# FFN of an adaLN block: h is transposed in two transfers, high half first, and the down product takes all high-half products before the low-half ones

## The chip, the cores and the metric

One Trainium2 chip, one core. The metric is the device time of one execution in microseconds, the median of several runs.

## The reference, cut to what matters

A block of two parts on x of shape (2, 4096, 512): a gated scan ("attention"), then an FFN on fp4-quantised activations and weights. The change lies in the FFN:

```python
h = _layernorm(x) * (1 + cb) + sb
gate = fp4_linear(h, w_gate); y = fp4_linear(h, w_up)     # 512 -> 1408
x = x + gb * fp4_linear(silu(gate) * y, w_down)           # 1408 -> 512
# fp4_linear(x, w) = quant_dequant(x) @ quant_dequant(w).T, blocks of 16 along the last dim
```

## The kernel before, in words

Each fp32 operand of a product is split into a high and a low fp16 half, and a product is three matmuls per block of 128 of the contraction: high x high, high x low, low x high. The FFN works on 64 tiles (NTA) of 128 tokens; LAST is 63. The hidden dimension F = 1408 is 11 blocks of 128 (KF) and three chunks of 512, 512 and 384 columns (CHUNKS). All tiles of one kind alternate between two buffers, p = i % 2.

The order of the work is written out by hand, one instruction stream per engine, with semaphores between them. For tile i:

- **TensorE** (`tile`, L990): gate_up(i, 0), down(i - 2), gate_up(i, 1), gate_up(i, 2). gate_up (L950) waits for xT_loaded and for the banks it writes (hidden_ready) and does 24 matmuls (L945). down (L958) waits for hT_loaded and gated_ready and does 33 matmuls (L966): per block of 128, the high half of hT with wd_hi and wd_lo, then the low half with wd_hi. The last tile has no down in its place: down(61), down(62) and then down_last (L972, matmuls L978 and L982), which already takes its high products first.
- **VectorE** (`tile`, L1414): hidden(i, 1), hidden(i, 2) (L1249: up times silu(gate), out of the banks), then the fp4 quantisation of h(i) (L1260 to L1309), mixed with that of x(i + 3), with hidden(i + 1, 0) between h_magic and h_round; then x_lo(i + 3) (L1242), gate_out(i - 1) (L1323, needs down(i - 1)) and h_lo(i) (L1315): h minus its high half, in fp16.
- **ScalarE** (`tile`, L814): silu of the chunks (L754), steps (L740, L767), ffn_apply (L733), x_hi (L746) and h_hi(i) (L761), the high half in fp16, as soon as VectorE has written the quantised h (L1309).
- **GpSimd** (`tile`, L645): shifts and scales, the adaLN products (L601, L603), L612, and the residual add (L632).
- **SyncE** issues all transfers in one order. `slot(i, p)` (L468): turn_h(i), turn_x(i + 3), load_normalised(i + 6), store(i - 1), load_residual(i + 1). turn_h (L441) waits for h_lo(i), then until down(i - 2) has left the buffer, and transposes both halves of h_half (22 blocks of 128 columns) into hT in one transfer. turn_x (L433) does the same for x (8 blocks), turn_u (L354) in the first stage (32 blocks). turn_last (L449) transposes the last h in four parts.

The last tile's work on VectorE, last_tile (L1386), and on ScalarE is cut in two parts.

Of the kernel before, what the change touches and what calls it, by code (L numbers as in the profile page):

```python
# [58 lines left out]
def adaln_block_kernel(nc, x, w_qkva, gamma, w_gate, w_up, w_down, c, w_mod, out):  # L59
# [3 lines left out]
    KF = F // P  # L63
# [19 lines left out]
    with ExitStack() as ctx:  # L83
# [3 lines left out]
        def sem(name):  # L87
            return ctx.enter_context(nc.semaphore(name))
# [6 lines left out]
        wd_hi, wd_lo = (t[:, :].rearrange("p (k n) -> p k n", k=KF) for t in wd_flat)  # L95
# [22 lines left out]
        def view(n):  # L118

            used[0] += n  # L120
            assert used[0] <= ARENA, used[0]
            return arena[:, used[0] - n:used[0]]
# [5 lines left out]
        def wait(eng, s, value):  # L128

            if not (isinstance(value, int) and value <= 0):  # L130
                eng.wait_ge(s, value)
# [159 lines left out]
        h = [view(F) for _ in range(2)]  # L291
        x_res = [view(D) for _ in range(2)]
        used[0] = 0
        h_half = [view(F).bitcast(F16).rearrange("p (h d) -> p h d", h=2) for _ in range(2)]
        hT = [view(F).bitcast(F16).rearrange("p (h k t) -> p h k t", h=2, k=KF) for _ in range(2)]
# [11 lines left out]
        g_bank, up_bank, d_bank = [bank[n] for n in (0, 4, 1)], [bank[n] for n in (2, 5, 3)], bank[6:8]  # L307
# [2 lines left out]
        x_res_loaded = [sem(f"x_res_loaded{p}") for p in range(2)]  # L310
        out_stored = [sem(f"out_stored{p}") for p in range(2)]
        xT_loaded = [sem(f"xT_loaded{p}") for p in range(2)]
        hT_loaded = [sem(f"hT_loaded{p}") for p in range(2)]
        last_hi_loaded, last_lo_loaded, last_x2_ready = sem("last_hi_loaded"), sem("last_lo_loaded"), sem("last_x2_ready")
        f_bn_ready, f_mv_ready, f_var_ready = sem("f_bn_ready"), sem("f_mv_ready"), sem("f_var_ready")
        f_rstd_ready, f_mr_ready, f_shift_ready = sem("f_rstd_ready"), sem("f_mr_ready"), sem("f_shift_ready")
# [11 lines left out]
        down_scale_ready, h_hi_ready, h_lo_ready = sem("down_scale_ready"), sem("h_hi_ready"), sem("h_lo_ready")  # L328
        down_ready, gated_ready, x2_ready = sem("down_ready"), sem("gated_ready"), sem("x2_ready")

        with nc.Block() as block:
            @block.sync
            def _(sp):
# [105 lines left out]
                                 transpose=True).then_inc(xT_loaded[p], 16)  # L439

                def turn_h(i, p):  # L441
                    sp.wait_ge(h_lo_ready, i + 1)
                    sp.nop(nofuse=True)
                    wait(sp, down_ready, i - 1)
                    sp.nop(nofuse=True)
                    sp.dma_start(hT[p].rearrange("p h k t -> p (h k) t"), h_half[p].rearrange("p h d -> p (h d)"),
                                 transpose=True).then_inc(hT_loaded[p], 16)

                def turn_last():  # L449

# [17 lines left out]
                def slot(i, p):  # L468

                    static = isinstance(i, int)  # L470
                    if not (static and i < 0):
                        turn_h(i, p)
                    if not (static and i + 3 >= NTA):
                        turn_x(i + 3, 1 - p)
                    if not (static and i + 6 >= NTA):
                        load_normalised(i + 6, p)
                    if not (static and i < 1):
                        store(i - 1, 1 - p)
                    if not (static and i + 1 >= NTA):
                        load_residual(i + 1, 1 - p)  # L480
# [13 lines left out]
                for t in range(NTA - 7, LAST - 1):  # L494
                    slot(t, t % 2)
                turn_h(LAST - 1, 0)
                turn_last()
                store(LAST - 2, 1)
# [168 lines left out]
            def _(act):  # L667
# [48 lines left out]
                for n in range(KD * 3):  # L716
                    if n == 4:
                        apply(0, 0)
                    k, part = n // 3, n % 3
# [37 lines left out]
                def h_hi(i, p, n=0, cut=slice(0, F)):  # L757

                    act.wait_ge(hq_ready, i + 1 + n)
                    wait(act, hT_loaded[p], 8 * (i - p))  # L760
                    act.activation(h_half[p][:, 0, cut], h[p][:, cut], ACT.Copy).then_inc(h_hi_ready, 1)  # L761

                def steps_of_h(i, p, n=0, cut=slice(0, F)):
# [50 lines left out]
                def tile(i, p, b, first, last, b3, b4):  # L814
                    if b == 0 and first:
                        silu(0, 0, 0, 2)
                        steps_of_h(0, 0)
                        ffn_apply(4, 0)
                        silu(1, 1, 0, 0)
                        h_hi(0, 0)  # L820
                        steps_of_x(3, 1)
                        x_hi(3, 1)
                        return
                    if b == B - 1 and last:
                        for n, (c0, c1) in enumerate(H_PARTS):
                            silu(i, p, b, n + 1)
                            steps_of_h(i, p, n, slice(c0, c1))
                        for n, (c0, c1) in enumerate(H_PARTS):
                            h_hi(i, p, n, slice(c0, c1))
                        return  # L830
                    silu(i, p, b, 1)
                    silu(i, p, b, 2)
                    if b3 is not None:
                        steps_of_x(i + 3, 1 - p)
                    steps_of_h(i, p)
                    if not (b == B - 1 and last):
                        silu(i + 1, 1 - p, b + last, 0)
                    if b4 is not None:
                        ffn_apply(i + 4, p)
                    if b3 is not None:  # L840
                        x_hi(i + 3, 1 - p)
                    h_hi(i, p)
# [4 lines left out]
            def _(pe):  # L847
# [18 lines left out]
                for n in range(KD * 3):  # L866
                    k, part = n // 3, n % 3
                    if n >= 4:
                        pe.wait_ge(wq_split, n - 3)
                    for m in range(CH):  # L870
                        last = pe.transpose(bank[4 + n % 4][:, m * P:(m + 1) * P],
                                            wq_nat[:, part * CH + m, k * P:(k + 1) * P], ident[:, :])
# [4 lines left out]
                for m in range(CH):  # L877
                    for k in range(KD):
                        last = pe.matmul(bank[3][:, m * B:(m + 1) * B], wmod[:, 2, k, m * P:(m + 1) * P], silu_c[:, k, :],
                                         start=(k == 0), stop=(k == KD - 1))  # L880
# [77 lines left out]
                def down(i, p):  # L958
                    if isinstance(i, int) and i == 0:
                        pe.wait_ge(x1_ready, NJ * NGA)  # L960
                    wait(pe, hT_loaded[p], 8 * (i - p) + 16)
                    wait(pe, gated_ready, i - 1)
                    m = 0
                    for k in range(KF):
                        for half, wt in ((0, wd_hi), (0, wd_lo), (1, wd_hi)):
                            last = pe.matmul(d_bank[p][:, :], hT[p][:, half, k, :], wt[:, k, :],  # L966
                                             start=(m == 0), stop=(m == 3 * KF - 1))
                            m += 1
                    last.then_inc(down_ready, 1)


# [18 lines left out]
                def tile(i, p, b, first, last, b3, b4):  # L990
                    gate_up(i, p, 0)
                    if isinstance(i, int) and i == 0:
                        turn_mix(NGA - 1, 1, (0, 1))
                    if not (isinstance(i, int) and (i < 2 or i == LAST)):
                        down(i - 2, p)
                    gate_up(i, p, 1)
                    if isinstance(i, int) and i == 0:
                        turn_mix(NGA - 1, 1, (2, 3))
                    gate_up(i, p, 2)

                tiles(pe, tile)
                down(LAST - 2, 1)
                down(LAST - 1, 0)
                down_last()

            @block.vector
            def _(dve):
# [68 lines left out]
                for n in range(KD * 3):  # L1076
                    k, part = n // 3, n % 3
# [234 lines left out]

                def h_lo(i, p, n=0, cut=WHOLE):
                    dve.wait_ge(h_hi_ready, i + 1 + n)
                    dve.tensor_tensor(h_half[p][:, 1, cut], h[p][:, cut], h_half[p][:, 0, cut],  # L1315
                                      ALU.subtract).then_inc(h_lo_ready, 1)

# [68 lines left out]
                def last_tile():  # L1386

                    at = [(n, slice(c0, c1)) for n, (c0, c1) in enumerate(H_PARTS)]
                    for n, cut in at:
                        hidden(LAST, 1, B - 1, n + 1)  # L1390
                        h_max(LAST, 1, n, cut)
                        h_scale(LAST, 1, n, cut)
                        h_recip(LAST, 1, n, cut)
                        if cut.stop == F:
                            h_largest(LAST, 1, n)
                            h_power(LAST, 1)
                        h_y(LAST, 1, n, cut)
                    for n, cut in at:
                        h_magic(LAST, 1, n, cut)
                        h_round(LAST, 1, n, cut)  # L1400
                    for n, cut in at:
                        h_quantised(LAST, 1, n, cut)
                    gate_out(LAST - 2, 1, B - 1)
                    for n, cut in at:
                        h_lo(LAST, 1, n, cut)
# [101 lines left out]
```

## Time and profile before

| | |
|---|---|
| median of 3 runs | 2003.8 us (2003.11 to 2004.44) |
| the profiled execution | 2004.49 us |
| its span | 2002.4 us |
| mean granted clock of TensorE | 0.987 |
| TensorE matmuls busy | 1940.2 us, 97% of the span |
| VectorE, GpSimd, ScalarE busy | 1709.6, 1213.2, 628.3 us |
| FFN stage | from about 620 us to the end |
| matmuls of gate and up (L945) x4608 | 361 ns mean, down (L966) x2079: 379 ns |

Matmuls overlap, so a mean duration is longer than the distance from one start to the next. In the timeline, a bracket behind a row is the idle time of the engine before it and what ended it; SPq is the queue of SyncE, on which the row's duration is the time for which the issue holds the queue. "DMA to landing" is the time from the start of the issue to the semaphore.

### The profile page before, as it was taken

To read this page: it belongs to the slowest core of one execution; us is meant where nothing else is said; L and a number is where in the kernel's file an instruction comes from. 1 tells how busy PE (TensorE), PEld (TensorE's weight loads), DVE (VectorE), ACT (ScalarE), POOL (GpSimd) and SP (SyncE) were. 2 spreads that over 40 slices of the span, in tenths; PEclk is the share of its full clock that TensorE was granted. 3 is DMA by queue.
4 is the path that set the end of the run, shared out by engine and by line. 5 is a ranking of instruction groups with operands and counts; after the bars stand their busy time and mean duration, and the time that the engine had idled before them with its cause. 6 is when DMAs were issued, how large, how long until landed. Compare 5 with 4: busy or idle time off the path is not lost.

```text
span 2002.4 us, 27116 instructions
## 1 busy us (share of the span) xinstructions
PE 1940.2 (97%) x9401; PEld 931.3 (47%) x9401; DVE 1709.6 (85%) x2089; ACT 628.3 (31%) x880; POOL 1213.2 (61%) x1082
## 2 busy tenths in 40 slices
PE   4979999999999999999999999999999999999998
PEld 2334444444444444444444444444444444444443
DVE  4677878787878999999999999999999999999985
ACT  2223343433332333233233233323322322332321
POOL 2346464646444676676676676676676676776731
PEclk7989999999999999999999999999999999999999
DMA  6846656575743433433433433433433333333333
GB/s 248 290 118 160 174 150 168 149 176 150 177 102 104 95 74 72 102 73 74 103 71 76 100 71 79 99 72 81 97 71 83 94 71 85 92 71 86 85 64 73
DMA packets 417964, 219.27 MB, mean 110 GB/s; under 512 B 356310, under 2 KB 356322, under 8 KB 417900
## 3 DMA queue, kind: packets, MB, share of 16 engines
q1 hardware_dynamic: 417900, 218.44, 43.9%
q8 instruction: 38, 0.62, 0.1%
q14 instruction: 26, 0.21, 0.0%
HBM read 96.48 MB, written 33.57 MB: 65 GB/s over the span
## 4 chain that ended last, share of the span: by engine, by line
PE 85%; DVE 6%; DMA 3%; issue 2%; POOL 2%; ACT 1%; SPq 0%; DVEq 0%; POOLq 0%; ACTq 0%
PE bank L945 42%; PE bank L966 21%; PE bank L892 19%; DMA arena<-arena 3%; PE bank L917 1%; DMA arena<-in_L_attn_W_qkva_dram 1%; DVE arena L1031 1%; PE bank L858 1%; POOL arena L537 1%; POOL arena L535 1%; DVE small L1092 0%; DVE bn L1020 0%; DVE arena L1140 0%; PE bank L978 0%; DVE arena L1302 0%
## 5 line engine op out<-in xcount | busy, mean ns | idle before, releaser
L945 PE MATMUL bank<-wgu_hi,arena 128*128 128x512 f16 (+1 forms) x3072 | 869.3, 361 | 2.0 <-DVE arena L1249 2.0
L945 PE MATMUL bank<-wgu_lo,arena 128*128 128x512 f16 (+1 forms) x1536 | 555.0, 361 | 0.0
L892 PE MATMUL bank<-arena,wq_hi 128*128 128x512 f16 x1536 | 459.8, 381 | 17.9 <-DMA arena<-arena 9.0
L945 PEld LDWEIGHTS bank<-wgu_hi,arena 128*128 128x128 f16 x3072 | 300.6, 98 | 309.9 <-issue 2.3
L966 PE MATMUL bank<-wd_hi,arena 128*128 128x512 f16 x1386 | 422.3, 379 | 4.2 <-DMA arena<-arena 4.2
L892 PE MATMUL bank<-arena,wq_lo 128*128 128x512 f16 x768 | 292.4, 381 | 0.0
L966 PE MATMUL bank<-wd_lo,arena 128*128 128x512 f16 x693 | 262.6, 379 | 0.0
L892 PEld LDWEIGHTS bank<-arena,wq_hi 128*128 128x128 f16 x1536 | 150.1, 98 | 196.8 <-issue 14.7
L945 PEld LDWEIGHTS bank<-wgu_lo,arena 128*128 128x128 f16 x1536 | 150.3, 98 | 153.7
L966 PEld LDWEIGHTS bank<-wd_hi,arena 128*128 128x128 f16 x1386 | 135.6, 98 | 168.4 <-DMA arena<-arena 2.9
L1249 DVE SCALAR_TENSOR_TENSOR arena<-bank,small,arena 128x512 f32<-128x512 f32 (+1 forms) x192 | 134.1, 699 | 91.7 <-PE bank L945 85.7
L632 POOL TENSOR_TENSOR arena<-arena 128x512 f32<-128x512 f32 x63 | 153.1, 2431 | 92.5 <-DVE arena L1323 92.5
L590 POOL TENSOR_TENSOR arena<-arena,ln_eps 128x1 f32<-128x1 f32 x64 | 12.1, 190 | 302.3 <-DVE arena L1202 302.3
L740 ACT ACTIVATE arena<-arena 128x512 bf16<-128x512 f32 x64 | 40.3, 630 | 420.2 <-DVE arena L1224 420.2
L601 POOL TENSOR_TENSOR arena<-arena,one_cb 128x512 f32<-128x512 f32 x64 | 163.1, 2548 | 4.6 <-ACT arena L733 4.6
L1309 DVE TENSOR_TENSOR arena<-arena 128x1408 f32<-128x1408 f32 (+1 forms) x65 | 160.0, 2463 | 2.2
L603 POOL TENSOR_TENSOR arena<-arena,sbb 128x512 f32<-128x512 f32 x64 | 156.3, 2443 | 5.0
L754 ACT ACTIVATE arena<-bank,small 128x512 f32<-128x512 f32 (+1 forms) x192 | 122.6, 640 | 115.7 <-PE bank L945 115.7
L761 ACT ACTIVATE arena<-arena 128x1408 f16<-128x1408 f32 (+1 forms) x65 | 88.2, 1359 | 220.8 <-DVE arena L1309 220.8
L1302 DVE SCALAR_TENSOR_TENSOR arena<-arena 128x1408 f32<-128x1408 bf16 (+1 forms) x65 | 142.7, 2195 | 0.1
L1140 DVE TENSOR_TENSOR_SCAN arena<-arena,bank 128x512 f32<-128x512 f32 x64 | 81.0, 1266 | 66.7 <-ACT arena L698 50.5
L892 PEld LDWEIGHTS bank<-arena,wq_lo 128*128 128x128 f16 x768 | 75.4, 98 | 91.7 <-issue 1.9
(136 smaller groups left out, 2653.1 us busy)
## 6 DMA issues: line engine op xcount, KB each, us to landing
arena<-in_L_attn_x_dram SPq DMA_DIRECT2D x32, 1024.0 KB, 5.4
arena<-x_scratch SPq DMA_DIRECT2D x128, 256.0 KB, 3.1
x_scratch<-arena SPq DMA_DIRECT2D x16, 1024.0 KB, 4.4
out_dram<-arena SPq DMA_DIRECT2D x64, 256.0 KB, 3.1
arena<-in_L_wmod_dram SPq DMA_DIRECT2D x6, 1024.0 KB, 8.7
arena<-in_L_attn_W_qkva_dram SPq DMA_DIRECT2D x1, 3072.0 KB, 15.2
wgu_hi<-in_L_ffn_w_gate_dram SPq DMA_DIRECT2D x1, 2816.0 KB, 13.4
wgu_lo<-in_L_ffn_w_up_dram SPq DMA_DIRECT2D x1, 2816.0 KB, 10.4
```

The lines of the kernel that those rows point to most:

```text
L601: pool.tensor_tensor(xn[p], xn[p], one_cb[:, b, :], ALU.mult).then_inc(f_cb_ready, 1)
L603: pool.tensor_tensor(xn[p], xn[p], sbb[:, b, :], ALU.add).then_inc(f_adaln_ready, 1)
L632: pool.tensor_tensor(gated[p], gated[p], x_res[p], ALU.add).then_inc(x2_ready, 1)
L754: act.activation(h[p][:, at:at + w], g_bank[n][:, 0:w], ACT.Silu, scale=col("gate_scale", B)[:, b:b + 1]).then_inc(silu_gate_ready, 1)
L761: act.activation(h_half[p][:, 0, cut], h[p][:, cut], ACT.Copy).then_inc(h_hi_ready, 1)
L892: last = pe.matmul(dst[m % 2][:, :].rearrange("p (j t) -> p j t", j=NJ), w[:, k, at], uT[p][:, half, :, k, :], start=(n == 0), stop=(n == ...
L945: last = pe.matmul(dst[n][:, 0:w], xT[p][:, half, k, :], wt[:, k, cut], start=(m == 0), stop=(m == 3 * KD - 1))
L966: last = pe.matmul(d_bank[p][:, :], hT[p][:, half, k, :], wt[:, k, :], start=(m == 0), stop=(m == 3 * KF - 1))
L1140: dve.tensor_tensor_scan(state[m], decay[m % 2], kv_bank[m % 2][:, :], 0.0 if first else state[m][:, GT - 1:GT], ALU.mult, ALU.add).then_i ...
L1249: dve.scalar_tensor_tensor(h[p][:, at:at + w], up_bank[n][:, 0:w], col("up_scale", B)[:, b:b + 1], h[p][:, at:at + w], ALU.mult, ALU.mult) ...
L1302: dve.scalar_tensor_tensor(h[p][:, cut], step_h[:, cut], MAGIC, t_h[:, cut], ALU.max, ALU.subtract).then_inc(hq_grid_ready, 1)
L1309: dve.tensor_tensor(blocks(h[p][:, cut]), blocks(h[p][:, cut]), sn_h[p][:, nb].unsqueeze(2).broadcast_to([P, nb.stop - nb.start, BLOCK]), ...
```

## The change

The transpose of h becomes two transfers, each with a semaphore of its own: the high half after h_hi, the low half after h_lo. Down waits for the high half, does its 22 products, waits for the low half and does its 11. ScalarE's h_hi waits for the high transfer of the tile two before, and VectorE's h_lo, which had no such wait, for the low one. The wait for the buffer (down_ready) comes ahead of both. down_last, turn_last and the rest stay.

```diff
-        hT_loaded = [sem(f"hT_loaded{p}") for p in range(2)]
+        hT_hi_loaded, hT_lo_loaded = ([sem(f"hT_{n}_loaded{p}") for p in range(2)] for n in ("hi", "lo"))
...
                 def turn_h(i, p):
-                    sp.wait_ge(h_lo_ready, i + 1)
-                    sp.nop(nofuse=True)
                     wait(sp, down_ready, i - 1)
                     sp.nop(nofuse=True)
-                    sp.dma_start(hT[p].rearrange("p h k t -> p (h k) t"), h_half[p].rearrange("p h d -> p (h d)"),
-                                 transpose=True).then_inc(hT_loaded[p], 16)
+                    for half, done, loaded in ((0, h_hi_ready, hT_hi_loaded[p]), (1, h_lo_ready, hT_lo_loaded[p])):
+                        sp.wait_ge(done, i + 1)
+                        sp.nop(nofuse=True)
+                        sp.dma_start(hT[p][:, half], h_half[p][:, half], transpose=True).then_inc(loaded, 16)
...
                 def h_hi(i, p, n=0, cut=slice(0, F)):
-                    wait(act, hT_loaded[p], 8 * (i - p))
+                    wait(act, hT_hi_loaded[p], 8 * (i - p))
...
                 def down(i, p):
-                    wait(pe, hT_loaded[p], 8 * (i - p) + 16)
+                    wait(pe, hT_hi_loaded[p], 8 * (i - p) + 16)
                     wait(pe, gated_ready, i - 1)
-                    m = 0
                     for k in range(KF):
-                        for half, wt in ((0, wd_hi), (0, wd_lo), (1, wd_hi)):
-                            last = pe.matmul(d_bank[p][:, :], hT[p][:, half, k, :], wt[:, k, :],
-                                             start=(m == 0), stop=(m == 3 * KF - 1))
-                            m += 1
+                        for wt in (wd_hi, wd_lo):
+                            pe.matmul(d_bank[p][:, :], hT[p][:, 0, k, :], wt[:, k, :],
+                                      start=(k == 0 and wt is wd_hi), stop=False)
+                    wait(pe, hT_lo_loaded[p], 8 * (i - p) + 16)
+                    for k in range(KF):
+                        last = pe.matmul(d_bank[p][:, :], hT[p][:, 1, k, :], wd_hi[:, k, :],
+                                         start=False, stop=(k == KF - 1))
                     last.then_inc(down_ready, 1)
...
                 def h_lo(i, p, n=0, cut=WHOLE):
                     dve.wait_ge(h_hi_ready, i + 1 + n)
+                    wait(dve, hT_lo_loaded[p], 8 * (i - p))
```

## Rows read from the trace of the kernel before

**Rows 1.** Windows: us; busy us of PE, PEld, DVE, ACT, POOL; clock, DMA share, GB/s.

```profile
640.00:700.00 60.00, 53.79 (x267) 25.72 (x265) 56.17 (x72) 18.20 (x24) 39.94 (x34) 1.00 0.36 81
653.00:672.00 19.00, 18.11 (x90) 8.84 (x91) 18.78 (x24) 6.34 (x8) 13.32 (x12) 1.00 0.17 44
700.00:1900.00 1200.00, 1200.00 (x5894) 576.51 (x5893) 1110.64 (x1347) 362.69 (x450) 831.07 (x675) 1.00 0.37 83
1984.00:1996.00 12.00, 7.58 (x26) 2.83 (x25) 3.27 (x5) 1.29 (x2) 3.88 (x3) 0.72 0.54 128
```

**Rows 2.** Waits of TensorE's matmuls from 600 us to the end.

```profile
PE bank L978 <- DMA arena<-arena: 4.4, 1, 4.4
PE bank L966 <- DMA arena<-arena: 4.2, 2, 2.4
PE bank L945 <- DVE arena L1249: 2.0, 1, 2.0
```

**Rows 3.** Chain of waits in order of time: start, us, what.

```profile
699.42 7.12 PE bank L966 x33
...
1955.91 0.63 DVE arena L1249
...
1988.73 7.19 PE bank L978 x22
1995.93 2.39 PE bank L982 x11
```

**Rows 4.** Timeline of TensorE: start, duration, line.

```profile
651.71 0.38 PE L945 MATMUL bank<-wgu_hi,arena 128*128 128x512 f16 x1
653.89 0.38 PE L966 MATMUL bank<-wd_hi,arena 128*128 128x512 f16 x1 [1.80 <-DMA arena<-arena]
...
675.06 0.38 PE L945 MATMUL bank<-wgu_hi,arena 128*128 128x512 f16 x1
677.87 0.39 PE L966 MATMUL bank<-wd_hi,arena 128*128 128x512 f16 x1 [2.43 <-DMA arena<-arena]
...
1319.35 0.38 PE L966 MATMUL bank<-wd_hi,arena 128*128 128x512 f16 x1
```

**Rows 5.** Timeline of ScalarE: h_hi of tiles 0, 1 and 2.

```profile
644.29 1.38 ACT L761 ACTIVATE arena<-arena 128x1408 f16<-128x1408 f32 x1 [0.22 <-DVE arena L1309]
...
668.58 1.38 ACT L761 ACTIVATE arena<-arena 128x1408 f16<-128x1408 f32 x1 [3.46 <-DVE arena L1309]
...
688.49 1.38 ACT L761 ACTIVATE arena<-arena 128x1408 f16<-128x1408 f32 x1 [3.46 <-DVE arena L1309]
```

**Rows 6.** Timeline of VectorE: h_lo(0), hidden(2, 0), h_lo(1).

```profile
646.53 2.02 DVE L1315 TENSOR_TENSOR arena<-arena 128x1408 f16<-128x1408 f32 x1
...
663.00 0.74 DVE L1249 SCALAR_TENSOR_TENSOR arena<-bank,small,arena 128x512 f32<-128x512 f32 x1
...
670.82 1.61 DVE L1315 TENSOR_TENSOR arena<-arena 128x1408 f16<-128x1408 f32 x1
```

**Rows 7.** Timeline of SyncE's queue: transposes of h (L446) and x (L438).

```profile
672.50 3.39 SPq L446 DMA_TRANSPOSE arena<-arena  x1
...
1312.61 3.31 SPq L446 DMA_TRANSPOSE arena<-arena  x1
1316.25 1.23 SPq L438 DMA_TRANSPOSE arena<-arena  x1
```

**Rows 8.** Lines L438 (x), L446 (h), L358 (u), in this order: landing.

```profile
DMA to landing us min/median/max: 3.0/3.1/3.9
...
DMA to landing us min/median/max: 5.1/5.3/6.7
...
DMA to landing us min/median/max: 6.7/6.7/8.2
```

**Rows 9.** Groups by form, 700 to 1900 us: busy, mean ns, idle before.

```profile
L1249 DVE SCALAR_TENSOR_TENSOR arena<-bank,small,arena 128x384 f32<-128x384 f32 x56 | 34.6, 617 | 75.0 <-PE bank L945 75.0
```

**Rows 10.** Waits of SyncE's queue: total us, times, longest.

```profile
SPq L443 <- DVE arena L1315: 902.3, 63, 17.4
```

## The prediction

> **What bounds the kernel now.** I read the busy table by stage first. From 700 to 1900 us TensorE is busy for the whole stretch; it lacks time only in the ramp of the FFN, 6.2 us between 640 and 700, and at the very end [rows 1]. A change that adds and removes no product can win nothing in the middle, so the question is only which idle time it reaches.
>
> TensorE's waits from 600 us on name it: 4.4 us at L978, 4.2 us in two waits at the down product of L966, both on the transpose of h, and 2.0 us at L945 on VectorE [rows 2]. The wait at L978 is down_last, which the diff leaves alone, and hidden (L1249) is not moved. Reach: the two waits at L966. They are down(0) and down(1). The timeline gives their true size, since the end of a matmul is modelled long. A down product of 33 matmuls takes 7.12 us, a pitch of 0.216 [rows 3]. The last matmul before the first stall starts at 651.71, so the next could start at 651.93 and starts at 653.89: **1.96 us**. Before the second it starts at 675.06, so 675.28 against 677.87: **2.59 us** [rows 4]. Together 4.55 us is the ceiling.
>
> **The change part by part.**
>
> *The early half.* In the profile of before, SyncE issues the whole transpose 0.07 us after h_lo, which ends at 648.55 for tile 0; h_lo(1) ends at 672.43 and the issue is at 672.50 [rows 6, 7]. ScalarE's h_hi had ended at 645.67 (644.29 + 1.38) and 669.96 (668.58 + 1.38) [rows 5]. The high transfers go out at about 645.73 and 670.02.
>
> *How long half a transfer takes.* No row has 11 blocks of 128 columns. x has 8: SyncE is held 1.23 us and it lands 3.1 us after issue; h has 22: 3.31 and 5.3; u has 32 and lands after 6.7 [rows 7, 8]. Between x and h that is 0.149 us held and 0.157 us of landing per block, so 11 blocks hold SyncE 1.68 us and land after 3.1 + 3 x 0.157 = **3.57 us**. Bounds: 3.1 (it can hardly beat 8 blocks) and 5.3 (it saves nothing by being half). I take 3.57, since three sizes lie near one line (u adds 0.14 per block to h). The Trainium skill (DMA: Bandwidth & Descriptors, Rules for kernel authors) speaks against splitting: many small transfers should be coalesced. In rows, two halves in series take some 7.1 us where one takes 5.3; but the first 3.6 of them start 2.5 us earlier and the rest lies under 22 products. By figures of the same page (about 2.0 us fixed, fitted there for DMAs from GpSimd, in the anatomy of one DMA; 261 GB/s for a transpose, among the latency facts) half of h, 0.36 MB, would be an estimated 3.4 us and the gain 0.2 us more; the whole h would be 4.8, where the trace has 5.3, so the rows are used.
>
> *down(0).* High half lands at 645.73 + 3.57 = 649.3, before TensorE is ready at 651.93: the 1.96 us go entirely. The low half, issued at 648.62, lands at 652.2; it is wanted after 22 products, 651.93 + 4.75 = 656.7.
>
> *down(1).* TensorE is now ready at 675.28 - 1.96 = 673.32. The chain of VectorE that makes h(1) does not start sooner: between 653 and 672 it is busy for 18.8 of 19.0 us [rows 1], and what it reads of TensorE was done long before. So the high half lands at 670.02 + 3.57 = 673.59, plus 0.05 for the wake: start 673.64, where it was 677.87. **Gain 4.23 us**; 0.3 us of the stall stay. The low half, issued 672.50, lands 676.1, wanted at 673.64 + 4.75 = 678.4.
>
> *Is it kept?* down(2) began at 699.42 without a wait [rows 2, 3]; it is due at 695.19. Its high half: h_hi(2) ends at 689.87 (688.49 + 1.38) [rows 5], lands 693.5. That is early enough by 1.7 us. Other inputs that TensorE meets earlier: hidden(2,0), done by 663.7 [rows 6], is wanted at gate_up(3,0), about 668.4 (one gate_up(3,0) of 24 x 0.216 = 5.2 before 673.6); hidden(3,0) comes a tile later, 683.6, and is wanted at gate_up(4,0), 690.0; the transposed x of tile 4 goes out 3.6 us after h(1), as in any tile [rows 7], and lands by 679.2 for the same 690.0. VectorE and ScalarE repeat their tile in 19.9 us when nothing holds them (668.58 to 688.49 [rows 5]) and TensorE needs 21.4 (29 tiles from 699.42 to 1319.35 [rows 3, 4]); in the steady part VectorE waits 75.0/56 = 1.34 us a tile for TensorE's third gate and up product [rows 9]. It catches up 4.2 us in some three tiles and then keeps its place behind TensorE.
>
> *Steady state.* There down(i) needs nothing: the whole transpose, issued at 1312.61, lands at 1317.9, and the product begins at 1319.35 [rows 4, 7, 8]. A slack of 1.4 us becomes over 5. Worth zero.
>
> *The queues.* SyncE waits 902 us in 63 waits at L443 [rows 10], so one more wait and one more issue per tile find it idle. The low half leaves it at 1312.61 + 1.68 = 1314.3, not 1315.9, so turn_x, the load, the store and the residual behind it go earlier, never later; they feed work with slack. VectorE's new wait in h_lo is for a transfer of two tiles ago: some 0.05 us, covered by the 1.34. ScalarE's wait is only renamed. The order of the 33 products changes, not their number or shapes. The wait between the 22nd and the 23rd is the very construct of down_last: its 22 high products run from 1988.73 to 1995.92 and the low ones go on at 1995.93, no gap [rows 3]. Zero.
>
> *The tail.* The chain of waits goes from TensorE to VectorE at 1955.91 (hidden of tile 62) and stays off TensorE until 1988.73 [rows 3]; from there the end is the old chain, moved as a block. Its one soft spot is the clock: after the last stall the granted clock is below full (a mean of 0.72 from 1984 to 1996 [rows 1]), and the 22 high products take 7.19 us [rows 3] instead of 22 x 0.216 = 4.75: about half of them ran at 1.2 GHz, half at 2.4. If after the shift the clock returns sooner or later, the end moves by at most 2.4 either way. In the ramp the stalls left the clock at 1.00 [rows 1], so nothing is won there.
>
> **Sum.** The profiled execution took 2004.49 us (span 2002.4, 2.1 around it): 2004.49 - 4.23 = 2000.3. The median of the runs is 0.7 below that execution: **1999.6 us**. About 0.2% (4.0 us) is what can be told from no change here, and this forecast stands on that line.
>
> **The rivals.**
> A. *Half a transfer is not faster.* If landing is mostly fixed for h's shape and the half takes 5.3 us, down(0) is still served in time (651.0), but down(1) starts at 675.37: gain 2.5, 2001.3. Against it: the line through 8, 22 and 32 blocks. For it: single landings of x reach 3.9 [rows 8]. 12%.
> B. *Hidden anyway, given back.* The 4.2 us are lost to another wait: VectorE is 94% busy in the ramp (56.2 of 60 us [rows 1]), and if gate_up or a down product then waits for it, the end stays at 2003.8. Against: the margins of 1.7 to 7 us above. 6%.
> C. *Slower: the wait in the middle of the product.* If weights can't be loaded ahead across it, one load of 98 ns (576.5 us over 5893 [rows 1]) is exposed in 63 products: + 6.2 us, 2003.8 - 4.2 + 6.2 = 2005.8. It decides from 4.2/63 = 67 ns a tile on. Against: the tail [rows 3], where the same construct shows no gap, though once only and with a satisfied wait on a constant; here it is on a register. 4%.
> D. *More:* the tail's clock returns sooner: up to 1997.3. 4%.
> The forecast, a gain of 3.6 to 4.8, has 74%.
>
> **How the numbers follow.** In the main case about seven in ten lie past 4.0 us: 0.52, with D 0.56 for faster. A, B, the rest of the main case and half of C make 0.39 for the same; 0.05 is left for slower. The range: main case 1999.0 to 2000.2, out to A (2001.3) and a run's scatter (2003.11 to 2004.44 before, so 0.7), and down for part of D: 1998.3 to 2002.2.
>
> **What would show it.** After: L966's waits fall from 4.2 to under 0.5 us; down(0) starts near 651.9 and down(1) near 673.6; SyncE shows two transposes of 1.7 us per tile, the first 2.5 us ahead of the other; landing about 3.6; 700 to 1900 unchanged at full. A landing near 5 shows A; L945 waiting for L1249 anew shows B; a pitch over 0.22 between the 22nd and 23rd product of a tile, or a tile period over 21.4, shows C. I would be wrong if the ramp's VectorE chain itself moved, or if the tail did not move as a block.

## The result, and the profile after

Seven runs of the changed kernel have a median of 1998.31 us (1996.01 to 2002.34), seven of the kernel before 2003.80 (2002.58 to 2005.08): a ratio of 0.9977, 95% interval 0.9967 to 0.9986. The change is faster by 0.23%. (The ratio and its interval are worked out from all the runs of the submission; it is not the quotient of the two medians, from which it differs by up to 0.1% here and below.) The profiled execution took 2000.46 us, with a span of 1998.3 (2002.4 before).

The profile first, in the order of the prediction. The windows of the changed kernel, columns as in [rows 1]:

```profile
640.00:700.00 60.00, 57.92 (x286) 27.74 (x285) 57.53 (x73) 18.73 (x25) 41.38 (x35) 1.00 0.40 87
653.00:672.00 19.00, 19.00 (x96) 9.20 (x95) 18.78 (x23) 6.34 (x8) 13.56 (x12) 1.00 0.29 53
700.00:1900.00 1200.00, 1200.00 (x5894) 576.52 (x5892) 1113.55 (x1349) 364.02 (x452) 834.02 (x678) 1.00 0.36 83
1984.00:1996.00 12.00, 10.05 (x33) 3.85 (x33) 1.44 (x2) 0.00 (x0) 0.41 (x1) 0.76 0.37 97
```

TensorE's idle time in the ramp falls from 6.2 to 2.1 us. The steady part is as it was: busy throughout, the same number of products. TensorE's waits from 600 us to the end (total, times, longest):

```profile
PE bank L980 <- DMA arena<-arena: 4.4, 1, 4.4
PE bank L945 <- DVE arena L1251: 2.0, 1, 2.0
```

Against [rows 2] the 4.2 us at the down product are gone from the list (a start late by 0.24 us is left at down(1)), and the other two waits stay (L980 and L1251 are the old L978 and L1249). Then the first high product of down(0), down(1) and down(2) in TensorE's timeline, and the queue of SyncE around h(1):

```profile
651.68 0.38 PE L965 MATMUL bank<-wd_hi,arena 128*128 128x512 f16 x1
...
673.31 0.39 PE L965 MATMUL bank<-wd_hi,arena 128*128 128x512 f16 x1
...
694.71 0.38 PE L965 MATMUL bank<-wd_hi,arena 128*128 128x512 f16 x1
```

```profile
669.79 3.85 SPq L447 DMA_TRANSPOSE arena<-arena  x2
673.79 1.42 SPq L438 DMA_TRANSPOSE arena<-arena  x1
```

A row of x2 is both transfers of a tile, with the wait between them. The line of the two transfers of h (x126) gives their landing:

```profile
DMA to landing us min/median/max: 3.5/3.6/4.7
```

The first issue for h(1) comes at 669.79 instead of 672.50 [rows 7]. Transposes of x follow it at 673.79. To leave the first stage out (it ended 0.24 us sooner in this execution), I count from the start of gate_up(2,0), where the wait at L945 ends [rows 2]: 646.75 before, 646.51 after. down(1) comes 31.12 us behind it before (677.87, [rows 4]) and 26.80 after; down(2), whose first matmul starts at 699.26 before, 52.51 and 48.20. **The ramp is 4.31 us shorter.** The chain of waits at the end:

```profile
1951.36 0.63 DVE arena L1251
...
1984.19 7.67 PE bank L980 x22
1991.86 2.39 PE bank L984 x11
```

VectorE takes up the tail at 1951.36, not 1955.91 [rows 3]: 4.55 us sooner, which is 4.31 + 0.24, so nothing was lost or won in sixty tiles. The 22 high products of down_last took 7.67 us instead of 7.19, and 0.48 go back. The spans differ by 4.1; the medians of the runs differ by 5.5. That last 1.4 us is not clear of the noise: the interval of the ratio is a gain of 2.8 to 6.6 us, and 4.1 lies in it. It was the open question of the experiments all the same, together with a scatter of 6 us where the first runs of before had shown 1.3.

### The profile page after: what moved, and what is told of

Read it like the earlier page. It is cut to its first block, busy times and chain, and to the rows that moved or that the text cites. A ratio compares the mean times of both kernels' runs of the same rounds, so it can differ in the third digit from the quotient of the medians.

```text
span 1998.3 us, 27281 instructions
## 1 busy us (share of the span) xinstructions
PE 1940.0 (97%) x9401; PEld 931.5 (47%) x9401; DVE 1710.8 (86%) x2089; ACT 628.3 (31%) x880; POOL 1212.9 (61%) x1082
## 4 chain that ended last, share of the span: by engine, by line
PE 84%; DVE 6%; DMA 3%; POOL 3%; issue 2%; ACT 1%; SPq 0%; DVEq 0%; POOLq 0%; ACTq 0%
PE bank L945 43%; PE bank L892 18%; PE bank L965 14%; PE bank L969 7%; DMA arena<-arena 2%; PE bank L917 1%; POOL arena L535 1%; POOL arena L537 1%; DMA arena<-in_L_attn_W_qkva_dram 1%; DVE arena L1033 1%; PE bank L858 1%; DVE bn L1022 0%; DVE arena L1142 0%; DVE small L1094 0%; PE bank L980 0%
## 5 line engine op out<-in xcount | busy, mean ns | idle before, releaser
L945 PE MATMUL bank<-wgu_hi,arena 128*128 128x512 f16 (+1 forms) x3072 | 869.3, 361 | 2.0 <-DVE arena L1251 2.0
L945 PE MATMUL bank<-wgu_lo,arena 128*128 128x512 f16 (+1 forms) x1536 | 555.0, 361 | 0.0
L945 PEld LDWEIGHTS bank<-wgu_hi,arena 128*128 128x128 f16 x3072 | 300.6, 98 | 309.9 <-issue 2.4
L945 PEld LDWEIGHTS bank<-wgu_lo,arena 128*128 128x128 f16 x1536 | 150.3, 98 | 153.7
L1251 DVE SCALAR_TENSOR_TENSOR arena<-bank,small,arena 128x512 f32<-128x512 f32 (+1 forms) x192 | 134.1, 701 | 87.2 <-PE bank L945 81.3
```

The source lines that it names most:

```text
L945: last = pe.matmul(dst[n][:, 0:w], xT[p][:, half, k, :], wt[:, k, cut], start=(m == 0), stop=(m == 3 * KD - 1))
L1251: dve.scalar_tensor_tensor(h[p][:, at:at + w], up_bank[n][:, 0:w], col("up_scale", B)[:, b:b + 1], h[p][:, at:at + w], ALU.mult, ALU.mult) ...
```

## The experiments

All times are medians in us; "ratio" is to the kernel before in the same submission, with its 95% interval. The last two columns are from the one profiled execution: from the start of gate_up(2,0) to that of down(2), and the mean granted clock of 640 to 700.

| run | median (range), n | ratio | ramp | clock |
|---|---|---|---|---|
| the change, first measurement | 1998.3 (1996.0 to 2002.3), 7 | 0.9977 (0.9967 to 0.9986) | 48.2 | 1.00 |
| e1_change_again | 1996.3 (1995.4 to 2000.7), 8 | 0.9972 (0.9961 to 0.9982) | 49.6 | 0.97 |
| e2_two_transfers_old_order | 2003.3 (1997.6 to 2005.6), 11 | 0.9995 (0.9984 to 1.0006) | 52.6 | 0.97 |
| e3_order_only | 2003.9 (2001.4 to 2004.9), 11 | 0.9999 (0.9990 to 1.0008) | 52.6 | 1.00 |
| e4_high_held | 2002.6 (1999.1 to 2004.6), 11 | 0.9995 (0.9986 to 1.0004) | 52.5 | 0.97 |
| e5_early_for_two_tiles | 1997.9 (1995.8 to 2001.7), 9 | 0.9977 (0.9967 to 0.9987) | 49.6 | 0.97 |
| e6_early_from_tile_2 | 1999.8 (1998.1 to 2004.5), 11 | 0.9991 (0.9982 to 1.0000) | 52.5 | 0.97 |
| e7_fill_ramp_stalls | 2000.3 (1999.3 to 2004.9), 11 | 0.9993 (0.9984 to 1.0002) | 52.5 | 1.00 |
| e8_change_with_fills | 1997.7 (1993.8 to 1998.0), 5 | 0.9966 (0.9952 to 0.9979) | 48.2 | 1.00 |
| e9_before_look_1, e11_before_look_2 | 2004.2 and 2004.3, 1 each | | 52.6, 52.4 | 1.00 |
| e10_down_later | 2000.7 (1998.4 to 2003.9), 11 | 0.9990 (0.9981 to 0.9999) | 51.2 | 1.00 |
| e12_fill_start_too | 1993.3 (1991.7 to 1994.6), 5 | 0.9956 (0.9943 to 0.9970) | 48.2 | 1.00 |

**The parts of the change, one by one.** e1 is the changed kernel again.

> The changed kernel once more, on one chip with the runs below. Theory (ramp only): the gain is the two stalls of down(0) and down(1), 4.3 us, and the rest of the first measurement's 5.5 us is scatter of the end, where the clock comes back at no fixed place: median 4 to 5 us under the kernel before. Rival (more than the ramp): something in the steady part or in the order of the products adds 1 to 1.5 us, so 5.5 us again.

By the medians it is 7.5 us under the kernel before (2003.8 in this submission), by the ratio 5.6 (3.6 to 7.8). That is more than either theory had, but the interval holds 4.3 as well as 5.5, so it decides nothing between them.

```diff
 # e2: the change, but in down
                     wait(pe, hT_hi_loaded[p], 8 * (i - p) + 16)
+                    wait(pe, hT_lo_loaded[p], 8 * (i - p) + 16)
...
-                        for wt in (wd_hi, wd_lo):
+                        for half, wt in ((0, wd_hi), (0, wd_lo), (1, wd_hi)):
```

> Two transfers as in the change, but down waits for both at its start and takes its products in the old order. Theory: a half lands 3.6 us after issue instead of 5.3, so the low half, issued after h_lo, lets down(1) start at about 676.1 on the clock of the kernel before (677.9 there): gain 1.8 us, most of it from the shorter last transfer. Rival (the early high half is all): without the new order nothing is won, gain 0.

```diff
 # e3: the kernel before; only the loops of down are those of the change
-                        for half, wt in ((0, wd_hi), (0, wd_lo), (1, wd_hi)):
+                        for wt in (wd_hi, wd_lo):
...
+                    for k in range(KF):
+                        last = pe.matmul(d_bank[p][:, :], hT[p][:, 1, k, :], wd_hi[:, k, :],
```

> The kernel before with the new order of the 33 products and nothing else; one transfer after h_lo. Theory: 0 (within 0.3 us in the profile, both stalls at L966 as before, 4.2 us). Rival (the order itself helps or costs at each tile): 63 times some 20 ns, so 1 us or more to either side.

```diff
 # e4, in turn_h
-                    for half, done, loaded in ((0, h_hi_ready, hT_hi_loaded[p]), (1, h_lo_ready, hT_lo_loaded[p])):
+                    for half, done, loaded in ((0, h_lo_ready, hT_hi_loaded[p]), (1, h_lo_ready, hT_lo_loaded[p])):
```

> The change, but the high transfer too is held until h_lo is done; the low one goes right behind it. Theory: the high half is issued at 672.5 on the clock of the kernel before and lands at 676.1, the low half lands under the 22 products: gain 1.8 us, as for two transfers in the old order, and 2.5 us less than the change. Rival (two transfers one behind the other take as long as one): the high half is no faster than the whole, gain 0 to 0.5.

The order alone is worth nothing that shows: e3 measures 0.9999, its steady part has the same 5894 products in 1200 us, and its waits show the old stalls:

```profile
PE bank L965 <- DMA arena<-arena: 4.3, 2, 2.5
```

e2 and e4 were to win 1.8 us each, and 1.6 and 1.7 of the 31.12 us to down(1) did go: it comes 29.52 us behind gate_up(2,0) in e2 (645.11 to 674.63) and 29.41 in e4 (643.67 to 673.08). So half a transfer is indeed quicker than a whole one. But at down(2) nothing is left of it, 52.6 and 52.5. The timeline of TensorE in e2 shows where it went in that execution:

```profile
674.63 0.38 PE L967 MATMUL bank<-wd_hi,arena 128*128 128x512 f16 x1 [2.43 <-DMA arena<-arena]
674.85 0.50 PE L967 MATMUL bank<-wd_lo,arena 128*128 128x512 f16 x1
675.14 1.06 PE L967 MATMUL bank<-wd_hi,arena 128*128 128x512 f16 x2
675.99 0.63 PE L967 MATMUL bank<-wd_lo,arena 128*128 128x512 f16 x1
676.42 1.06 PE L967 MATMUL bank<-wd_hi,arena 128*128 128x512 f16 x2
...
678.47 0.38 PE L967 MATMUL bank<-wd_lo,arena 128*128 128x512 f16 x1
```

Behind a stall of 2.4 us the products start, from the third on, 0.43 us apart, the pitch of 1.2 GHz, until 678; then 0.216 again. Its window, and one of e4:

```profile
675.00:680.00 5.00, 5.00 (x18) 1.92 (x16) 4.85 (x12) 2.29 (x3) 4.48 (x7) 0.66 0.52 160
```

```profile
670.00:680.00 10.00, 7.75 (x29) 3.04 (x28) 9.82 (x19) 3.29 (x4) 6.41 (x9) 0.83 0.76 177
```

In both, down(2) comes 23.07 or 23.08 us behind down(1) instead of 21.39: the stall cost its length and 1.7 us more. The Trainium skill (TensorE: Matmul & The Clock Gate, Loop structure matters more than you think) warns of this form, a DMA wait ahead of products that then run cold; the trace agrees, already with 2.4 us of idle time, in this execution though not in every one (e3 and the kernel before have the same stall and no drop).

**Which tiles.** e5 has the early high transfer for tiles 0 and 1 alone, e6 for all others.

```diff
 # e5 (e6: the two branches exchanged)
-                        sp.wait_ge(done, i + 1)
+                        sp.wait_ge(done if isinstance(i, int) and i < 2 else h_lo_ready, i + 1)
```

> The change for tiles 0 and 1 alone; from tile 2 on the high transfer is held until h_lo. Theory (only down(0) and down(1) count): all of the gain. Median 4.3 to 6 us under the kernel before; from the start of gate_up(2,0) to the start of down(2) 48.2 us as in the changed kernel (52.5 before), where no clock drop falls into it. Rival (the steady part adds): 1 us or more is missing against the change.

> The other half: early high transfers from tile 2 on, both transfers held until h_lo for tiles 0 and 1. Theory: no more than e4_high_held, which measured 0 to 1.2 us of gain; down(1) starts where the low half lets it, and 1.8 us at most are won there, less 1.7 where the clock drops behind the stall. Rival (the steady part counts): 2 us or more of gain beyond e4.

e5 has the whole gain, 0.9977 as the change. e6 measures 0.9991, which its interval does not tell from e4's 0.9995, with 52.5 us of ramp. 61 of the 63 early transfers are worth nothing that these runs can show. In the profiles of e1 and e5 the clock fell too, behind the stall that the change leaves, at gate_up(2,0):

```profile
640.00:650.00 10.00, 8.13 (x30) 3.40 (x31) 8.04 (x9) 3.11 (x5) 4.75 (x4) 0.83 0.49 94
```

down(0) starts 6.87 us behind gate_up(2,0) there (641.87 to 648.74) instead of 5.17; hence 49.6 and not 48.2.

**The clock, alone.** e7 makes nothing ready sooner; it keeps TensorE busy where it would wait. The added products go to banks that nothing reads before they are overwritten.

```diff
 # e7: the kernel before
+                    if n == 0 and isinstance(i, int) and i == 2:     # gate_up(2, 0)
+                        pe.wait_ge(x1_ready, NJ * NGA)
+                        for _ in range(8):
+                            pe.matmul(d_bank[0][:, :], wd_hi[:, 0, 0:P], wd_hi[:, 1, :], start=True, stop=True)
...
+                    if isinstance(i, int) and i < 2:                 # down(i)
+                        for _ in range((8, 11)[i]):
+                            pe.matmul(d_bank[p][:, :], wd_hi[:, 0, 0:P], wd_hi[:, 1, :], start=True, stop=True)
 # e8: the change, with the first of these, and ahead of down_last:
+                    pe.wait_ge(hidden_ready, NC * LAST + 1)
+                    for _ in range(20):
+                        pe.matmul(g_bank[0][:, :], wd_hi[:, 0, 0:P], wd_hi[:, 1, :], start=True, stop=True)
```

> The kernel before, but TensorE does 8 unneeded products ahead of gate_up(2,0), 8 ahead of down(0) and 11 ahead of down(1), into a bank that is overwritten, where it would sit idle; nothing is ready earlier. Theory (a stall in the ramp costs its length, and in some executions 1.7 us more, as the clock drops behind it, seen at 675 to 680 us in e2 and e4): the profile has the same places as before, 31.1 us from gate_up(2,0) to down(1), clock 1.00 from 640 to 700; the median is 0 to 1.5 us lower. Rival (the clock in the ramp never costs the kernel before): 0, within 0.5.

> The changed kernel with such fills at the two waits that are left: 8 products ahead of gate_up(2,0) and 20 ahead of down_last, where TensorE sits idle for 2.0 and 4.4 us. Theory: no wait gets shorter, but down_last's 22 high products run at the full clock, 4.75 us instead of 6.2 to 7.7, and no drop follows gate_up(2,0): 1.5 to 3 us under the changed kernel, 7 to 9 under the kernel before. Rival (the clock returns by itself whatever was done before): 22 products still 6 to 7.7 us, no gain over the change.

e7's ramp is as long as before, 52.5 us, and its 11 times fall in two groups: seven from 1999.3 to 2000.6, with a mean granted clock of 0.990 or 0.991, and four from 2004.1 to 2004.9, with 0.987 or 0.988. Its median is 2.3 us under that of the kernel before beside it (2002.6), but the interval of the ratio reaches 1.0002. That fits a drop that the kernel before suffers in some executions, and does not prove it. For the tail, e8's chain of waits shows it:

```profile
1984.17 4.92 PE bank L987 x22
1989.09 2.39 PE bank L991 x11
```

The wait ends where it did (1984.17 against 1984.19), but the 22 products take 4.92 us instead of 7.67: 2.8 us, for 20 products that compute nothing. The rival, that the clock returns by itself whatever ran before, is out. In the runs this is not told apart from the noise, and the expectation was missed: e8 was to be 7 to 9 us under the kernel before and is 5.0 by the medians (2002.6 beside it), and e5, without fills, has 1997.9 in the same submission.

**Where the groups come from.** Two more profiles of the kernel before were to show its other group.

> The kernel before, unchanged, for one more profile. The times of its runs fall in groups, about 2001.7 with a granted clock of 0.988 to 0.989, about 2004 with 0.987, and a few at 2007. Theory: TensorE comes through the start, 30 to 60 us, at a mean clock of either 0.54 or some 0.7, and reaches gate_up(2,0) near 646.5 or 3 to 5 us sooner; where it is sooner, a drop of the clock follows one of the ramp's three stalls and takes 1.7 us back. So either gate_up(2,0) at 646 and 52.5 us from there to down(2), or at 642 to 643 and 54.2. Rival: the groups come from the end (7.2 or 6.2 us for the 22 high products) and the ramp is 52.5 in all.

> The kernel before once more, for the other group of e9_before_look_1 if it falls so; the same two cases: gate_up(2,0) near 646 and 52.5 us to down(2), or at 642 to 643 and 54.2.

Both fell into the same group as the first, gate_up(2,0) at 646.3 and 646.5, a clock of 0.54 from 30 to 60 us, no drop in the ramp; so they tell nothing of the other group. The other kernels fill the gap: windows 30 to 60 of e9 and, in the next fence, of e1.

```profile
30.00:60.00 30.00, 20.82 (x74) 14.00 (x73) 11.58 (x22) 13.08 (x24) 13.67 (x17) 0.54 0.64 217
```

```profile
30.00:60.00 30.00, 20.45 (x84) 11.45 (x83) 12.10 (x23) 13.09 (x24) 13.67 (x17) 0.74 0.66 213
```

The profiles of e1, e4, e5 and e10 have a clock of 0.69 to 0.74 there and reach gate_up(2,0) at 641.6 to 643.7; the others (e12 apart) have 0.53 to 0.60 and reach it at 645.1 to 646.8. The code of the start is the same in all of them. TensorE's timeline shows where the time goes, first in the first profile of the changed kernel (a clock of 0.54 from 30 to 60 us), then in e1, which is the same kernel:

```profile
46.14 6.83 PE L879 MATMUL bank<-silu_c,arena 128*128 128x2 f32 x32
52.89 12.91 PE L858 MATMUL bank<-arena,silu_c 128*2 128x512 f32 x24
```

```profile
45.62 3.75 PE L879 MATMUL bank<-silu_c,arena 128*128 128x2 f32 x32
49.31 12.13 PE L858 MATMUL bank<-arena,silu_c 128*2 128x512 f32 x24
```

These 32 products, some 46 us in, take 6.8 us in every profile with the slow start and 3.8 to 4.0 in the four with the quick one. With the 24 behind them they end at 65.80 and at 61.44: of these 4.4 us, e1 had 0.5 before them. e12 adds to e8 nine products ahead of each of two waits of 9.2 to 9.6 us that TensorE has just before them:

```diff
                 for n in range(KD * 3):
+                    if n in (4, 8):
+                        for _ in range(9):
+                            pe.matmul(bank[2][:, :], ident[:, :], wq_nat[:, 0, :], start=True, stop=True)
```

> e8_change_with_fills, and 9 unneeded fp32 products (128 x 512, into a bank not yet in use) ahead of the second and of the third four groups of transposes of W_qkva, where TensorE sits idle for 9.6 us each (L871). Theory (the groups of times come from the clock of the start, 30 to 60 us): the granted clock there rises from 0.54 to 0.74 towards 1, gate_up(2,0) starts at 640 to 643 in every execution instead of at 642 or 646.5, and the times lie within 2 us of each other, near the lowest of e8, 1994 or less. Rival 1 (the groups have another origin): a spread of 4 us or more stays. Rival 2: the filling products end later than what they wait for, and the start gets longer; then all times rise together.

```profile
0.00:30.00 30.00, 19.32 (x56) 7.15 (x57) 13.31 (x21) 3.88 (x6) 1.24 (x12) 1.00 0.87 311
30.00:60.00 30.00, 29.16 (x102) 13.11 (x102) 12.27 (x23) 12.81 (x24) 13.68 (x17) 0.89 0.68 227
```

The clock of the start rises to 0.89, the 32 products take 3.7 us (e8: 6.8), and gate_up(2,0) starts at 640.5, where e8 has it at 646.5. e12 differs from e8 in nothing but the start, and all its five runs have a mean granted clock of 0.995 to 0.997 (e8: 0.988 to 0.991), so the clock of the start is shown to be worth several us. The times lie within 2.9 us, 1991.7 to 1994.6; I had expected within 2, near or under 1994. (Five runs of e8 lie within 4.2, so the spread alone says little.) At 0.9956 of the kernel before (0.9943 to 0.9970) e12 has the lowest ratio of all, though the interval overlaps e8's.

**Another way to the same stall.** e10 leaves the transfers alone and takes down(0) and down(1) one gate_up later.

```diff
 # e10: the kernel before, in TensorE's tile
-                    if not (isinstance(i, int) and (i < 2 or i == LAST)):
+                    early = not (isinstance(i, int) and (i < 4 or i == LAST))
+                    if early:
                         down(i - 2, p)
                     gate_up(i, p, 1)
+                    if isinstance(i, int) and i in (2, 3):
+                        down(i - 2, p)
```

> The kernel before with one transfer and the old order of products, but for tiles 0 and 1 down comes one gate_up later on TensorE (behind gate_up(2,1) and gate_up(3,1)). Theory: the wait for hT(0) and hT(1) is hidden by 5.2 us of products, so the 4.2 us at L966 go with no second transfer; in their place gate_up(2,1) waits 1.1 us for hidden(1,1), which VectorE ends at about 653.1: gain 3 to 3.5 us in the ramp. Rival (VectorE sets the ramp): down later makes gate_out or a later down late, and less than 2 us are won.

```profile
642.05 0.38 PE L945 MATMUL bank<-wgu_hi,arena 128*128 128x512 f16 x1 [1.48 <-DVE arena L1252]
648.53 0.39 PE L945 MATMUL bank<-wgu_hi,arena 128*128 128x512 f16 x1 [1.15 <-DVE arena L1252]
693.23 0.39 PE L966 MATMUL bank<-wd_hi,arena 128*128 128x512 f16 x1 [1.76 <-DMA arena<-arena]
```

These are all of TensorE's waits from 640 to 700. The 1.15 us for hidden(1,1) came as computed, and both old stalls are gone; but down(2) now waits 1.76 us, and only 1.3 us of the ramp are won (51.2). I had not followed h(2): VectorE makes it no sooner, its whole transfer lands when it did, and it had had only a little to spare. The rival was right. It also shows what the early half does for the change beyond the two stalls: its transfer goes out 2.5 us earlier and takes 1.7 us less, so down(2) can be served some 4.2 us sooner as well.

## Why the prediction was right, and where it fell short

- *The number.* The gain in the profile, 4.3 us, lies in the main case of 3.6 to 4.8; the gain of the medians, 5.5, lies outside it. The median of 1998.31 is at the very edge of the range, which began at 1998.3, and e1's 1996.3 is below it. The low end was there for rival D, a tail whose clock returns sooner, and in the profile the tail was slower. So the mechanism was right, and that the median fell inside is in part luck.
- *The bound and its reach.* Right. Only the two waits at L966 were in reach, the order of the products costs and gives nothing (e3), and the steady part is worth nothing (e5, e6; 1200 of 1200 us busy).
- *Half a transfer.* Computed 3.57 us to landing from three sizes, measured 3.6, least 3.5. By the Trainium skill (DMA: Bandwidth & Descriptors, Anatomy of one DMA and Latency and other measured facts), in the two figures used in the prediction, 3.4 was the estimate; the row differs by 0.2. SyncE was held 1.39 us in the median by one transfer, not 1.68; as its queue has room, that hung on nothing. By the Trainium skill (DMA: Bandwidth & Descriptors, Rules for kernel authors), many small transfers should become one large one, as under 64 KB they are mostly overhead. Here a half is 0.36 MB, and that rule did not decide: the two halves are ready 2.5 us apart, and the second lies under products.
- *down(0) and down(1).* Computed 1.96 + 2.27 = 4.23 us; measured 4.31. down(1) was to start at 673.64 on the clock of before; it did at 673.55 (673.31 + 0.24). The 695.19 for down(2) was counted from the chain's 699.42; by the timeline's 699.26 it was due at 695.03, and it came at 694.95 (694.71 + 0.24).
- *Kept.* Right: VectorE's idle time for the third product from 700 us on fell from 75.0 [rows 9] to 72.0 us, and the 1.35 us that it had waited just before, at 694, are gone: it caught up 4.3 us. TensorE met no new wait. Rivals A and B are out. So is C: the low products follow the 22 without a gap, 651.68 + 22 x 0.216 = 656.43, and the first low product of down(0) starts at 656.43.
- *The tail as a block.* Right to 0.01 us up to down_last; there the clock took 0.48 us back, within the stated 2.4.
- *The step that fell short* is the sentence that in the ramp the stalls left the clock at 1.00, "so nothing is won there". It was read from one execution. In the profiles of e2, e4 and e6 the clock fell behind the stall of down(1), and took 1.7 us. The change removes that stall, but leaves the one at gate_up(2,0), behind which the clock fell in e1 and e5. No profile of the kernel before shows a drop in the ramp, so what the change wins by it is not shown.
- *The scatter* was taken from three runs, 0.7 us; it is 6 us. The largest part that a profile shows is the step of some 4 us in the start, which the change does not touch.
- *The chances.* A, B, the rest of the main case and half of C add up to 0.42, not to 0.39, and leave 0.02 for slower. Nothing hangs on it.

So the forecast of 1999.6 stood 1.3 us above the measured median. All 15 runs of the changed kernel have a median of 1997.4, the 86 of the kernel before 2003.2. Of these 5.8 us, 4.3 are shown in the profile. Whether there is a rest is not certain, as the intervals of both ratios hold 4.3. If there is, two causes are at hand: the clock drop behind the removed stalls, up to 1.7 us in a part of the executions, and the share of executions that got the quicker start (a mean clock of 0.990 or more have five of the eight runs of e1, and none of the 30 of the kernel before beside them). Both would raise the mean clock. How they divide it stays open, since no profile of the kernel before fell into an execution with a quick start or with a drop in the ramp.

## What to carry to other kernels

Splitting a transfer pays where its parts are ready at different times and the consumer can begin with the first, and then only where the consumer in fact waits: here twice in 63 tiles. Follow a removed stall to the next tiles before counting it: in their profiles e2 and e4 gave theirs back to the clock, and e10 lost 1.2 us of its gain to hidden(1,1) and 1.8 to down(2). And read the granted clock behind every stall of a bound TensorE in more than one execution; idle time that cannot be removed may still be worth filling.

## What the runs showed of the hardware

A stall of TensorE of 2.0 to 2.4 us was followed by products at 1.2 GHz in five of the eleven profiled executions without added products (0.66 in e2's window, 0.83 in e1's), at a cost of 1.7 us each; in the other six, stalls of up to 2.5 us were followed by none. Products that compute nothing, run while TensorE would be idle, kept the clock: 4.92 us for 22 products where 6.2 to 7.7 were measured without, and in the start 3.7 us for 32 fp32 products where 3.8 to 6.8 were. The time to landing of a transpose within SBUF grew by 0.14 to 0.17 us a block: 3.1, 3.6, 5.3 and 6.7 us for 8, 11, 22 and 32 blocks of 128 columns.
